# Weights and zero tile moved ahead, experts before shared in the last batch, stores by tile, and new orders on four engines

## Chip, cores and metric

One Trainium2 chip, all 8 cores; each core runs the same program on its own 4 of the 32 batches, with no exchange between cores. The metric is device microseconds of the slowest core. The kernel before takes 184.74 us (median of 3 runs, 184.41 to 185.25).

## What is computed

A gated cross-attention block followed by a mixture-of-experts block, in float32. For each batch, `x` is 256 rows by 256 features and the context is 77 rows by 128:

```python
x = x + tanh(g_xattn) * xattn(layernorm(x), ctx, ctx)   # 16 heads of 16, q/k/v/o projections with biases, softmax
x = x + tanh(g_ffn) * ffn(layernorm(x))
# ffn: shared expert of width 256 (silu(x Wg) * (x Wu)) Wd, plus 8 experts of width 128,
# router softmax over 8, the top 2 keep their probability as coefficient, the others get 0
routed = einsum('eth,te->th', (silu(gate) * up) @ experts_down, coef)
```

## The kernel before, in words

The features lie on partitions, the 256 rows of a batch are the free dimension (S), or two tiles of 128 rows on partitions (TPB = 2). Matmul operands that need accuracy are split in a high part rounded to the fast matmul type and a low part (the rest), and each product is three matmuls (`PARTS`). `..._hi` functions run on ScalarE (ACT), `..._lo` functions on VectorE (DVE) or GpSimd (POOL).

Each engine has one order, written out by hand as a list of calls at the end of its block (from L471, L631, L840 and L941). Each call waits on counting semaphores and runs in the order of its list: a waiting call holds all that stands behind it on its engine.

Attention of batch b: `norm_stats`, `inv_std1`, `norm`, `turn_x` (transposes to PSUM `ps_a`), `x_out`, `queries`, `queries_hi`/`queries_lo`, then eight steps `scores(b, s)` (PE) -> `maxima` (DVE) -> `exps` (ACT), two PSUM banks `ps_s` deep; `turn_p` transposes the probabilities, `probs_out` (ACT for part 0, DVE for parts 1 and 2) copies them out, `attend(b, t)` multiplies them with `vbd`, the values of all four batches spread block by block. `vbd` is zeroed by `values_zero` (L902, POOL) and filled once by `spread_values` (L218): after `values_out(0)` and `values_out(1)` (L509) SP issues 12 small SBUF to SBUF DMAs, and only then loads batches 2 and 3 and the last three pieces of the ffn weights. `attend(0, 0)` waits for all of them. Then `normalise`, `turn_o`, `attended_out`, `out_proj`, `residual`.

The ffn of batch b: `norm2_stats`, `inv_std2`, `norm2`, `turn_x2`, `x2_hi`, `x2_lo`; then ten chunks m = 0 to 9 of 128 columns, of which 0 and 1 are the shared expert and 2 to 9 the experts. A chunk is `gate_up` (12 matmuls, PE L444), `gate_tanh` (ACT), `gate` and `hidden` (DVE), for an expert `weighted` (POOL L928, times its coefficients), `hidden_hi` (ACT L611), `hidden_lo` (POOL L933), `down` (6 matmuls, PE L466, adding up in `ps_d`). `hf` and `h2` have HBUF = 3 buffers, so `hidden` of chunk n waits for `hidden_lo` of chunk n - 3 and `hidden_hi` for `down` of n - 3. `gate_up` of chunk n waits for `hidden` of n - 2. `route`, `top2`, `coefs`, `turn_coefs`, `coefs_out` make the coefficients; `spread_coefs` (SP) writes them to DRAM and reads them back over all partitions (L252, L261). `add_up(b)` (L810) adds `ps_d` to the rows, and `store(b)` (L266) writes them.

The weights are split once, in six pieces: `weights_hi(n)` on ACT (L621), `weights_lo(0)` on DVE, `weights_lo(1)` to `(5)` on POOL (L938).

At the start `keep_warm(48)` (L307) runs matmuls on a tile of zeros `nought` that DVE's `invariants` writes (L818), behind `norm_stats(0)`.

## Time and profile before

| | before |
|---|---|
| median of 3 runs | 184.74 us |
| the profiled execution | 184.46 us |
| its slowest core (5), first to last instruction | 182.3 us |
| the other seven cores | 179.8 to 181.2 us (granted clock 0.986 to 1.000; core 5: 0.981) |
| PE busy | 163.6 us, 90% of the span |
| POOL, DVE, ACT busy | 110.9, 99.1, 99.0 us |

PE is TensorE's matmuls and PEld its weight loads; SPq is SyncE issuing DMAs. Times are from the start of the span of core 5. "Granted clock" is the share of TensorE's full 2.4 GHz, 0.50 being 1.2 GHz. A line number stands for a function above.

### The profile page before, as it was taken

Reading aid. Unit: us, or ns where it says so; the run is one execution under the profiler, and the core shown is the slowest. Engines: PE = TensorE matmul, PEld = TensorE weight load, DVE = VectorE, ACT = ScalarE, POOL = GpSimd, SP = SyncE. Lnnn points to the kernel's source line nnn. Section 1 sums busy time; section 2 is a strip of 40 time slices with the busy share of each in tenths; the row PEclk is TensorE's granted clock in tenths of the full one; section 3 lists DMA queues with packets and bytes.
Section 4 is the critical chain, followed back from the end, with each engine's and each line's share of the span. In section 5 each row is a group of like instructions: output and inputs, shape, how many; then the busy total and the mean of one; then the engine's idle time right before and its main releaser. Section 6 shows DMA issues by size and latency. Waiting matters only on the chain.

```text
span 182.3 us, 3698 instructions; the slowest of 8 cores (179.8 to 182.3 us)
## 1 busy us (share of the span) xinstructions
PE 163.6 (90%) x1244; PEld 155.9 (86%) x1244; DVE 99.1 (54%) x292; ACT 99.0 (54%) x298; POOL 110.9 (61%) x144
## 2 busy tenths in 40 slices
PE   0998757877896999999999999999999999999982
...
GB/s 105 246 317 162 31 39 184 349 24 0 4 0 0 45 191 2 0 5 2 0 52 240 1 0 4 2 0 4 222 11 36 25 2 234 0 12 46 4 0 58
DMA packets 6093, 12.11 MB, mean 66 GB/s; under 512 B 693, under 2 KB 3900, under 8 KB 5564
## 3 DMA queue, kind: packets, MB, share of 16 engines
...
## 4 chain that ended last, share of the span: by engine, by line
PE 72%; DVE 7%; ACT 6%; SPq 5%; issue 5%; DMA 3%; POOL 2%; ACTq 0%; DVEq 0%; POOLq 0%
PE ps_gu L444 26%; PE ps_d L466 12%; PE ps_c L376 11%; SPq L228 5%; PE ps_c L395 4%; PE ps_s L344 3%; PE ps_a L315 3%; PE ps_d L307 3%; PE ps_b L363 3%; DMA x<-in_x 1%; POOL h L933 1%; PE ps_a L407 1%; POOL hf L928 1%; ACT qs L548 1%; DMA vbd<-vn 1%
## 5 line engine op out<-in xcount | busy, mean ns | idle before, releaser
L933 POOL TENSOR_TENSOR h<-hf,h 128x256 fp32r<-128x256 f32 x40 | 29.1, 736 | 25.0 <-ACT h L611 24.9
L444 PE MATMUL ps_gu<-x2T,wg 128*128 128x256 f32 x240 | 36.4, 287 | 0.3 <-issue 0.3
L444 PE MATMUL ps_gu<-x2T,wu 128*128 128x256 f32 x240 | 35.3, 282 | 0.0
L466 PE MATMUL ps_d<-wd,h 128*128 128x256 f32 x240 | 34.0, 285 | 0.5 <-POOL h L933 0.4
L444 PEld LDWEIGHTS ps_gu<-x2T,wg 128*128 128x128 f32 x240 | 31.6, 188 | 0.7 <-issue 0.5
L558 ACT ACTIVATE pr<-ps_s,mx 128x77 f32<-128x77 f32 x128 | 30.8, 349 | 2.5 <-DVE mx L702 2.4
L444 PEld LDWEIGHTS ps_gu<-x2T,wu 128*128 128x128 f32 x240 | 31.6, 188 | 0.0
L466 PEld LDWEIGHTS ps_d<-wd,h 128*128 128x128 f32 x240 | 30.6, 189 | 0.9 <-ACT h L611 0.8
L928 POOL TENSOR_TENSOR hf<-hf,ffn_whole 128x256 f32<-128x256 f32 x32 | 23.3, 736 | 8.3 <-DVE hf L803 6.3
L376 PE MATMUL ps_c<-vbd,pT 128*128 128x136 f32 (+1 forms) x160 | 22.9, 303 | 4.7 <-DMA vbd<-vn 3.0
L376 PEld LDWEIGHTS ps_c<-vbd,pT 128*128 128x128 f32 (+1 forms) x160 | 21.7, 209 | 5.7 <-issue 3.2
L911 POOL TENSOR_TENSOR kbd<-kt,consts 128x616 fp32r<-128x616 f32 x16 | 19.4, 1225 | 8.8 <-DVE kt L686 4.7
L596 ACT ACTIVATE ffn_whole<-ps_gu 128x256 f32<-128x256 f32 x31 | 12.0, 387 | 22.1 <-PE ps_gu L444 22.1
L795 DVE SCALAR_TENSOR_TENSOR ffn_whole<-ffn_whole,ps_gu 128x256 f32<-128x256 f32 x31 | 13.0, 419 | 19.9 <-ACT ffn_whole L596 19.6
L803 DVE TENSOR_TENSOR hf<-ps_gu,ffn_whole 128x256 f32<-128x256 f32 x40 | 16.8, 422 | 11.1 <-POOL ffn_whole L920 9.4
L611 ACT CAST h<-hf 128x256 fp32r<-128x256 f32 x40 | 16.3, 412 | 11.9 <-POOL hf L928 8.8
L702 DVE TENSOR_REDUCE mx<-ps_s 128x4 f32<-128x308 f32 x32 | 14.7, 473 | 7.4 <-PE ps_s L344 7.2
L344 PE MATMUL ps_s<-kbd,qs 128*128 128x308 f32 x64 | 15.8, 342 | 1.5 <-ACT pr L558 1.5
L548 ACT ACTIVATE qs<-ps_a,consts 64x256 fp32r<-64x256 f32 x16 | 7.5, 467 | 9.4 <-PE ps_a L315 8.9
L344 PEld LDWEIGHTS ps_s<-kbd,qs 128*128 128x128 f32 x64 | 10.1, 194 | 2.5 <-DVE qs L695 1.7
L920 POOL TENSOR_TENSOR ffn_whole<-ffn_whole 128x256 f32<-128x256 f32 x9 | 6.6, 734 | 5.8 <-ACT ffn_whole L601 5.8
L938 POOL TENSOR_TENSOR wu<-ffn_whole,wu 128x1280 fp32r<-128x1280 f32 x2 | 5.9, 2934 | 6.6 <-ACT wu L621 6.6
...
## 6 DMA issues: line engine op xcount, KB each, us to landing
ffn_whole<-coef_scratch SPq DMA_DIRECT2D x4, 1024.0 KB, 5.3
...
x<-in_x SPq DMA_DIRECT2D x4, 256.0 KB, 3.2
out<-x SPq DMA_DIRECT2D x4, 256.0 KB, 2.9
wk<-in_wk SPq DMA_DIRECT2D x1, 256.0 KB, 4.5
wq<-in_wq SPq DMA_DIRECT2D x1, 256.0 KB, 4.9
```

Of the source, the lines that this page charges most:

```text
L344: last = mm(ps_s[:, s % 2, 0:HALF], qs[:, g, t * P:(t + 1) * P], kbd[:, n, g], start=(n == 0), stop=(n == 1))
L376: last = mm(ps_c[:, m * VW:(m + 1) * VW], pT[0:rows, t, at], vbd[0:rows, i, :, m, b], start=(i == 0), stop=(i == NB - 1))
L444: last = mm(ps_gu[:, n_ch % 2, at:at + S], w2[:, w, k, m * P:(m + 1) * P], x2T[:, b % 2, a, k], start=(n == 0), stop=(n == 3 * KD - 1))
L466: last = mm(ps_d[:, t * D:(t + 1) * D], h2[:, n_ch % HBUF, a, t * P:(t + 1) * P], wd[:, w, m], start=(m == 0 and n == 0 and t == 0), stop= ...
L558: last = nc.scalar.activation(pr[:, t, m, at:at + LK], ps_s[:, s % 2, j * LK:(j + 1) * LK], ACT.Exp, bias=mx[:, s, j:j + 1])
L611: nc.scalar.copy(h2[:, n_ch % HBUF, 0], hf[:, n_ch % HBUF]).then_inc(f_hhi, 1)
L702: V.tensor_reduce(mx[:, s], ps_s[:, s % 2, 0:HALF].rearrange("p (j k) -> p j k", j=HPS), AX.X, ALU.max, negate=True).then_inc(a_mx, 1)
L795: V.scalar_tensor_tensor(sg[:, c], th[:, c], 1.0, ps_gu[:, c, 0:S], ALU.add, ALU.mult).then_inc(f_sg_dve, 1)
L803: V.tensor_tensor(hf[:, n_ch % HBUF], ps_gu[:, c, S:2 * S], sg[:, c], ALU.mult).then_inc(f_h, 1)
L911: G.tensor_tensor(kbd[:, :, g].rearrange("p n (j k) -> p n j k", j=HG), kt[:, b, :, g].unsqueeze(2).broadcast_to([P, 2, HG, LK]), key_mask ...
L928: G.tensor_tensor(v, v, coef_rows[b % 2][:, m - NSH], ALU.mult).then_inc(f_hc, 1)
L933: G.tensor_tensor(h2[:, n_ch % HBUF, 1], hf[:, n_ch % HBUF], f32(h2[:, n_ch % HBUF, 0]), ALU.subtract).then_inc(f_hlo, 1)
```

## The change

- `invariants()` runs ahead of the wait for the first load, so `nought` is written first; `keep_warm` runs 42 matmuls, not 48.
- The load of `wv` is issued ahead of `wq`; `keys(2)` and `values(1)` run earlier on PE, and `values_out(1)` ahead of the queries on ACT.
- In batch 3 the chunks run in the order experts, shared (`column_of`): the last two chunks need no coefficient.
- For these two chunks `hidden_lo` runs on DVE (`lo_on_dve`), with its own semaphore (`halved`).
- `add_up` works on one tile of 128 rows; in batch 3 the second tile adds up in a bank of `ps_s` (`d_cols`), each tile has its own signal (`f_ylast`) and its own store.
- All four orders are written anew.

The diff, cut; the order lists are shown where the prediction speaks of them, new lines alone:

```diff
+def column_of(b, m):
+    return (m + NSH) % NCH if b == B - 1 else m
+
+
+def lo_on_dve(n_ch):
+    return n_ch >= NCH * B - NSH
+
+
...
+        def d_cols(b, t):
+            return ps_s[:, 0, 0:D] if b == B - 1 and t else ps_d[:, t * D:(t + 1) * D]
+
...
+        def halved(n_ch):
+
+            on_dve = [lo_on_dve(n) for n in range(n_ch + 1)]
+            return (f_hlo_dve, sum(on_dve)) if on_dve[-1] else (f_hlo, n_ch + 1 - sum(on_dve))
...
+            sp.dma_start(wv[:], wv_in).then_inc(l_wv, 16)
             sp.dma_start(wq[:], wq_in).then_inc(l_wq, 16)
-            sp.dma_start(wv[:], wv_in).then_inc(l_wv, 16)
...
             def store(b):
-                sp.wait_ge(f_acc, b + 1)
-                sp.dma_start(out[b].rearrange("(t p) d -> p t d", p=P), x1[:, b]).then_inc(st_out, 16)
+                if b < B - 1:
+                    sp.wait_ge(f_acc, TPB * (b + 1))
+                    sp.dma_start(out[b].rearrange("(t p) d -> p t d", p=P), x1[:, b]).then_inc(st_out, 16)
+                else:
+                    for t in range(TPB):
+                        sp.wait_ge(f_acc, TPB * b + t + 1)
+                        sp.dma_start(out[b, t * P:(t + 1) * P], x1[:, b, t]).then_inc(st_out, 16)
 
             spread_coefs(0)
             for b in range(B):
                 if b + 1 < B:
                     spread_coefs(b + 1)
                 store(b)
-            sp.wait_ge(st_out, 16 * B)
+            sp.wait_ge(st_out, 16 * (B - 1 + TPB))
...
+                c = column_of(b, m)
                 for w2, at in ((wg, 0), (wu, S)):
                     n = 0
                     for k in range(KD):
                         for a, w in PARTS:
-                            last = mm(ps_gu[:, n_ch % 2, at:at + S], w2[:, w, k, m * P:(m + 1) * P], x2T[:, b % 2, a, k],
+                            last = mm(ps_gu[:, n_ch % 2, at:at + S], w2[:, w, k, c * P:(c + 1) * P], x2T[:, b % 2, a, k],
                                       start=(n == 0), stop=(n == 3 * KD - 1))
                             n += 1
...
+                pe.wait_ge(*halved(n_ch))
...
                 if m == 0 and b > 0:
-                    pe.wait_ge(f_acc, b)
+                    pe.wait_ge(f_acc, TPB * b)
+                if m == 0 and b == B - 1:
+                    pe.wait_ge(a_exp, NSTEP * B)
                 for t in range(TPB):
                     for n, (a, w) in enumerate(PARTS):
-                        last = mm(ps_d[:, t * D:(t + 1) * D], h2[:, n_ch % HBUF, a, t * P:(t + 1) * P], wd[:, w, m],
-                                  start=(m == 0 and n == 0 and t == 0), stop=(m == NCH - 1 and n == 2),
+                        last = mm(d_cols(b, t), h2[:, n_ch % HBUF, a, t * P:(t + 1) * P], wd[:, w, column_of(b, m)],
+                                  start=(m == 0 and n == 0 and (t == 0 or b == B - 1)), stop=(m == NCH - 1 and n == 2),
                                   skip_group_check=True)
-                last.then_inc(f_y, 1)
-
-            keep_warm(48); keys(0); keys(1); turn_x(0); values(0); keys(2); queries(0); keys(3); values(1)
-            scores(0, 0); scores(0, 1); bias_through_wo(); scores(0, 2); scores(0, 3); turn_x(1); turn_p(0, 0, 0)
+                    if n_ch == NCH * B - 1:
+                        last.then_inc(f_ylast, 1)
+                if n_ch < NCH * B - 1:
+                    last.then_inc(f_y, 1)
+
+            keep_warm(42); keys(0); keys(1); keys(2); turn_x(0); values(0); values(1); queries(0); keys(3)
+            scores(0, 0); scores(0, 1); bias_through_wo(); scores(0, 2); scores(0, 3); turn_p(0, 0, 0); turn_x(1)
...
+            scores(1, 5); turn_p(1, 0, 1); turn_p(1, 0, 2); attend(1, 0); turn_x2(0); scores(1, 6); scores(1, 7)
+            turn_p(1, 1, 0); gate_up(0, 0); gate_up(0, 1); turn_p(1, 1, 1); turn_p(1, 1, 2); route(0)
+            gate_up(0, 2); attend(1, 1); turn_coefs(0); down(0, 0); turn_x(2); gate_up(0, 3); queries(2)
+            turn_o(1); gate_up(0, 4); scores(2, 0); scores(2, 1); out_proj(1); scores(2, 2); down(0, 1)
+            gate_up(0, 5); scores(2, 3); scores(2, 4); turn_p(2, 0, 0); gate_up(0, 6); down(0, 2); turn_p(2, 0, 1)
...
+            gate_up(3, 2); down(2, 8); down(2, 9); gate_up(3, 3); gate_up(3, 4); down(3, 0); gate_up(3, 5)
+            down(3, 1); down(3, 2); gate_up(3, 6); gate_up(3, 7); down(3, 3); gate_up(3, 8); down(3, 4)
+            gate_up(3, 9); down(3, 5); down(3, 6); down(3, 7); down(3, 8); down(3, 9)
...
+                if column_of(b, m) < NSH:
                     act.wait_ge(f_h, n_ch + 1)
                 else:
-                    act.wait_ge(f_hc, E * b + m - NSH + 1)
+                    act.wait_ge(f_hc, E * b + column_of(b, m) - NSH + 1)
...
+            norm(0); keys_hi(0); keys_hi(1); keys_hi(2); values_out(0); values_out(1); queries_hi(0, 0)
+            gains_tanh(); queries_hi(0, 1); wr_hi(); keys_hi(3); queries_hi(0, 2); queries_hi(0, 3); exps(0, 0)
             exps(0, 1); norm(1); exps(0, 2); exps(0, 3); probs_out(0, 0); exps(0, 4); exps(0, 5); weights_hi(0)
...
+            attended_out(0); exps(1, 2); exps(1, 3); weights_hi(3); probs_out(1, 0); weights_hi(4); exps(1, 4)
+            norm2(0); exps(1, 5); x2_hi(0); exps(1, 6); exps(1, 7); probs_out(1, 1); gate_tanh(0, 0)
+            gate_tanh(0, 1); gate_tanh(0, 2); route_exp(0); hidden_hi(0, 0); weights_hi(5); hidden_hi(0, 1)
+            coefs_out(0); gate_tanh(0, 3); queries_hi(2, 0); queries_hi(2, 1); queries_hi(2, 2); attended_out(1)
...
+            hidden_hi(3, 4); gate_tanh(3, 7); hidden_hi(3, 5); hidden_hi(3, 6); hidden_hi(3, 7); gate_tanh(3, 8)
+            gate_tanh(3, 9); hidden_hi(3, 8); hidden_hi(3, 9)
...
+            def invariants():
+                V.memset(nought[:], 0.0).then_inc(w_nought, 1)
+                V.memset(eps[:], EPS).then_inc(w_zero, 1)
+                V.memset(half_neg[:], -0.5).then_inc(w_zero, 1)
+                V.memset(minus[:], -1.0).then_inc(w_zero, 1)
+
             def norm_stats(b):
+                if b == 0:
+                    invariants()
...
-                    dve.wait_ge(f_hlo, n_ch - HBUF + 1)
+                    dve.wait_ge(*halved(n_ch - HBUF))
...
+            def hidden_lo(b, m):
+                n_ch = NCH * b + m
+                dve.wait_ge(f_hhi, n_ch + 1)
+                V.tensor_tensor(h2[:, n_ch % HBUF, 1], hf[:, n_ch % HBUF], f32(h2[:, n_ch % HBUF, 0]), ALU.subtract
+                                ).then_inc(f_hlo_dve, 1)
+
+            def add_up(b, t):
+                if b < B - 1:
+                    dve.wait_ge(f_y, NCH * (b + 1))
+                else:
+                    dve.wait_ge(f_ylast, t + 1)
                 if b == 0:
                     dve.wait_ge(w_half, 1)
-                rows = x1[:, b].rearrange("p a b -> p (a b)")
-                V.scalar_tensor_tensor(rows, ps_d[:], gains[:, 2:3], rows, ALU.mult, ALU.add).then_inc(f_acc, 1)
+                V.scalar_tensor_tensor(x1[:, b, t], d_cols(b, t), gains[:, 2:3], x1[:, b, t], ALU.mult, ALU.add
+                                       ).then_inc(f_acc, 1)
...
+            norm_stats(0); keys_lo(0); bv_spread(); x_out(0); keys_lo(1); ones(); norm_stats(1); keys_lo(2)
+            queries_lo(0, 0); queries_lo(0, 1); maxima(0, 0); keys_lo(3); maxima(0, 1); queries_lo(0, 2)
+            queries_lo(0, 3); maxima(0, 2); maxima(0, 3); x_out(1); maxima(0, 4); maxima(0, 5); probs_out(0, 0, 1)
+            probs_out(0, 0, 2); maxima(0, 6); maxima(0, 7); queries_lo(1, 0); bias_gained(); norm_stats(2)
+            normalise(0, 0); maxima(1, 0); queries_lo(1, 1); probs_out(0, 1, 1); probs_out(0, 1, 2)
+            queries_lo(1, 2); weights_lo(0); maxima(1, 1); normalise(0, 1); queries_lo(1, 3); maxima(1, 2)
+            maxima(1, 3); residual(0); norm2_stats(0); probs_out(1, 0, 1); probs_out(1, 0, 2); maxima(1, 4)
...
+            hidden(0, 0); probs_out(1, 1, 1); gate(0, 1); probs_out(1, 1, 2); top2(0); coefs(0); gate(0, 2)
+            hidden(0, 1); normalise(1, 1); x_out(2); hidden(0, 2); queries_lo(2, 0); queries_lo(2, 1)
...
+            gate(3, 9); hidden(3, 9); hidden_lo(3, 8); hidden_lo(3, 9); add_up(3, 0); add_up(3, 1)
...
-                G.tensor_tensor(v, v, coef_rows[b % 2][:, m - NSH], ALU.mult).then_inc(f_hc, 1)
+                G.tensor_tensor(v, v, coef_rows[b % 2][:, column_of(b, m) - NSH], ALU.mult).then_inc(f_hc, 1)
...
+            values_zero(); inv_std1(0); keys_spread(0, 0); keys_spread(0, 1); inv_std1(1); keys_spread(0, 2)
+            keys_spread(0, 3); keys_spread(1, 0); keys_spread(1, 1); keys_spread(1, 2); biased(0); inv_std1(2)
+            keys_spread(1, 3); weights_lo(1); weights_lo(2); keys_spread(2, 0); inv_std2(0); biased(1)
+            weights_lo(3); keys_spread(2, 1); wr_lo(); weights_lo(4); keys_spread(2, 2); keys_spread(2, 3)
+            hidden_lo(0, 0); gate(0, 3); inv_std1(3); hidden_lo(0, 1); weighted(0, 2); weighted(0, 3)
+            weighted(0, 4); hidden_lo(0, 2); inv_std2(1); hidden_lo(0, 3); weighted(0, 5); hidden_lo(0, 4)
+            gate(0, 6); weights_lo(5); hidden_lo(0, 5); weighted(0, 6); biased(2); hidden_lo(0, 6); weighted(0, 7)
...
+            hidden_lo(2, 9); weighted(3, 0); weighted(3, 1); hidden_lo(3, 0); weighted(3, 2); hidden_lo(3, 1)
+            hidden_lo(3, 2); weighted(3, 3); weighted(3, 4); hidden_lo(3, 3); weighted(3, 5); hidden_lo(3, 4)
+            weighted(3, 6); weighted(3, 7); hidden_lo(3, 5); hidden_lo(3, 6); hidden_lo(3, 7)
```

## Rows read from the trace of the kernel before

**Rows 1.** The page, part 2: busy tenths of PE in 40 slices of 4.6 us.
```profile
PE   0998757877896999999999999999999999999982
```

**Rows 2.** Stretches of core 5: us, busy of PE, granted clock, DMA share, GB/s.
```profile
0.00:9.72 9.72, 5.11 (x49) 1.00 0.70 184
...
17.40:28.40 11.00, 5.89 (x34) 1.00 0.13 35
28.40:42.80 14.40, 12.85 (x80) 0.88 0.49 172
42.80:60.60 17.80, 14.48 (x115) 1.00 0.00 1
60.00:64.00 4.00, 3.84 (x19) 0.57 0.21 68
60.60:173.50 112.90, 112.74 (x898) 0.98 0.14 46
```

**Rows 3.** Timeline to 10 us: start, us, engine, line, operation; in brackets idle before.
```profile
4.61 5.11 PE L307 MATMUL ps_d<-nought 128*128 128x128 bf16 x48 [4.61 <-DVE nought L818]
...
6.84 1.09 ACT L524 ACTIVATE xh<-x,shift,rstd 128x256 f32<-128x256 f32 x2 [4.82 <-POOL shift L882]
```

**Rows 4.** DMA issues: KB each, median us from issue to landing.
```profile
ffn_whole<-coef_scratch SPq DMA_DIRECT2D x4, 1024.0 KB, 5.3
...
wk<-in_wk SPq DMA_DIRECT2D x1, 256.0 KB, 4.5
```

**Rows 5.** Groups of core 7, 10 to 12 us: busy us, mean ns of one.
```profile
L323 PE MATMUL ps_s<-cT,wk 128*128 128x308 f32 x4 | 1.7, 552 | 0.0
```

**Rows 6.** The same group of core 5, 9 to 12 us.
```profile
L323 PE MATMUL ps_s<-cT,wk 128*128 128x308 f32 x4 | 1.3, 436 | 0.0
```

**Rows 7.** Timeline 17 to 33 us of core 5.
```profile
17.39 9.55 SPq L228 DMA_DIRECT2D vbd<-vn  x12
17.39 1.83 ACT L558 ACTIVATE pr<-ps_s,mx 128x77 f32<-128x77 f32 x8
...
24.50 0.91 PE L344 MATMUL ps_s<-kbd,qs 128*128 128x308 f32 x4
...
28.42 1.93 PE L376 MATMUL ps_c<-vbd,pT 128*128 128x136 f32 x13 [3.01 <-DMA vbd<-vn]
...
32.83 0.59 ACT L567 COPY pT<-ps_b 128x512 f32<-128x512 f32 x1 [3.79 <-PE ps_b L363]
```

**Rows 8.** The chain that ended last: start, us, what, number of instructions.
```profile
28.42 3.52 PE ps_c L376 x20
...
34.90 2.61 PE ps_c L376 x20
...
42.87 1.26 ACT wg L621
...
168.63 1.45 PE ps_gu L444 x12
```

**Rows 9.** Timeline 49 to 60 us.
```profile
49.32 0.95 PE L444 MATMUL ps_gu<-x2T,wg 128*128 128x256 f32 x6 [0.32 <-issue]
...
57.97 1.26 POOL L894 TENSOR_TENSOR x<-x,bo_gained 128x512 f32<-128x512 f32 x1
58.14 1.12 DVE L789 TENSOR_TENSOR coef<-ex,einv 128x16 f32<-128x16 f32 x1
...
59.31 0.38 PE L452 MATMUL ps_a<-consts,coef 128*8 128x128 f32 x2 [1.73 <-DVE coef L789]
```

**Rows 10.** Timeline at 146 us: the coefficients of batch 3.
```profile
146.58 0.18 DVE L789 TENSOR_TENSOR coef<-ex,einv 128x16 f32<-128x16 f32 x1
```

**Rows 11.** Timeline after 173 us.
```profile
173.50 3.28 PE L466 MATMUL ps_d<-wd,h 128*128 128x256 f32 x24
...
177.22 1.67 PE L466 MATMUL ps_d<-wd,h 128*128 128x256 f32 x12 [0.43 <-POOL h L933]
...
178.92 0.75 DVE L810 SCALAR_TENSOR_TENSOR x<-ps_d,gains,x 128x512 f32<-128x512 f32 x1 [3.92 <-PE ps_d L466]
```

More of the change, by code:

```diff
@@ L475, in _ @@
-            attend(0, 1); scores(1, 2); scores(1, 3); turn_o(0); out_proj(0); scores(1, 4); turn_p(1, 0, 0)
-            scores(1, 5); turn_p(1, 0, 1); turn_p(1, 0, 2); attend(1, 0); turn_x2(0); scores(1, 6)
-            turn_p(1, 1, 0); scores(1, 7); gate_up(0, 0); gate_up(0, 1); route(0); gate_up(0, 2); gate_up(0, 3)
-            turn_p(1, 1, 1); turn_p(1, 1, 2); down(0, 0); turn_coefs(0); down(0, 1); attend(1, 1); turn_x(2)
-            gate_up(0, 4); turn_o(1); gate_up(0, 5); out_proj(1); queries(2); gate_up(0, 6); scores(2, 0)
```

166 lines of the change are left out of this document (63 added, 103 removed).

## The prediction, written before the changed kernel was run

> **What bounds the kernel now.** I read the slices first [rows 1]: PE is at nine tenths or more from the 14th slice, about 60 us, to the last but one; before that it has holes. The stretches put sizes on it [rows 2]: from 60.60 to 173.50 PE is busy 112.74 of 112.90 us. So no reordering there can gain anything beyond 0.2 us, it can only lose. What can be won lies before 60 us and behind 173.5. The holes: 4.6 us until the zero tile is written, then 5.1 us of warm-up that compute nothing [rows 3]; 11.00 − 5.89 = 5.1 us from 17.40 to 28.40; 14.40 − 12.85 = 1.6 us up to 42.80; 17.80 − 14.48 = 3.3 us up to 60.60. The waits name the causes: `attend(0, 0)` starts at 28.42, 3.0 us late, on the last of 12 spreading DMAs, whose first was issued at 17.39 [rows 7], and `turn_coefs(0)` starts at 59.31, 1.73 us late, on the coefficients [rows 9].
>
> **The clock.** In the rows of the clock, 28.40 to 42.80 has a mean of 0.88 and 60.60 to 173.50 one of 0.98 [rows 2]; TensorE falls to 1.2 GHz behind the holes at 25 to 28 and 57 to 59 us. The price is seen in `attend`: 20 matmuls take 3.52 us at 28.42 and 2.61 us at 34.90 [rows 8]. From 60.00 to 64.00 the mean is 0.57: (1 − 0.57) · 4 = 1.7 us of work lost [rows 2]. The other cores, which have at most the first slow stretch, end at 179.8 to 181.2 us by the table, core 5 at 182.3.
>
> **Head.** With the zero tile first, the warm-up starts at about 0.9 us in place of 4.61 and lasts 42 · 5.11 / 48 = 4.5 us, to 5.4. `wk` is issued at 2.19 and lands 4.5 later [rows 4], at 6.7; there the keys start, in place of 9.6. `xh` is there at 6.84 + 1.09 = 7.93 [rows 3]: it hangs on the load of x and on GpSimd's memset of `vbd`, which nothing moves. Three keys take 1.6 us, so `turn_x(0)` runs at 8.3, in place of 10.65: 2.3 us. ACT has `keys_hi`, both `values_out` and then the queries in its list; it gives 0.3 back. I take **−2.0** for the first `exps`, 15.4 in place of 17.39 [rows 7]. `wv` ahead of `wq` costs `wq` some 0.5 us; `queries(0)` waits for `xT` until 10, so it is hidden.
>
> **The spreading of values.** It starts behind `values_out(1)`, which now follows `values_out(0)` directly: at 11.4 in place of 17.39. It takes 28.42 − 17.39 = 11.0 us, so it lands at 22.4. `attend(0, 0)` stands behind `scores(0, 7)`, done before at 24.50 + 0.91 = 25.4, now 2.0 earlier, at 23.4. The wait is gone, with 1.0 us to spare, and attention of batch 0 goes on 5.0 us earlier. What is late next is ACT: at 32.83 it had been idle for 3.79 us [rows 7], and it had been full for the 11 us before. With the idle time gone it gives its successors 3.8 us; but one more weight piece (`weights_hi(4)`, 1.26 us [rows 8]) now stands ahead of `norm2(0)`, of which 1.0 us lies on the path. So **−2.8** more, and `gate_up(0, 0)` at 49.32 − 4.8 = 44.5. Loads of batches 2 and 3 and of the last three weight pieces stand behind the spreading on SP and come some 6 us earlier too; `norm_stats(2)`, now at 25 us on DVE, needs the first of them at 24.
>
> **Coefficients of batch 0.** Before, 59.31 − 49.32 = 10.0 us lie between `gate_up(0, 0)` and `turn_coefs(0)`. Now PE has three `gate_up` (1.45 each [rows 8]), `route`, two transposes and `attend(1, 1)` there; DVE has `top2` and `coefs` behind `route`. I count 8.9 us: **−1.1**. Behind it I see a new wait. On ACT, `coefs_out(0)` stands behind `hidden_hi(0, 1)`, and this waits for `hidden(0, 1)`, which DVE now does only after `coefs(0)` and `gate(0, 2)`. `turn_x(2)` on PE waits for `coefs_out(0)`, and `gate_up(0, 3)` is queued behind it. `down(0, 0)` covers 0.7 us, **+1.2** stay. The slow stretch at 60 to 64 us goes with the long hole: **−1.7**. From there PE is full in either order. In batch 3 the coefficients are wanted two chunks earlier. They land 5.3 us after the issue [rows 4], some 7 after `turn_coefs(3)`; PE has 11.5 us of work from there to `down(3, 0)`, and POOL two `weighted` and a `hidden_lo` between, of some 0.7 each (512 columns cost 1.26 [rows 9]). That is hidden, with about 2 us to spare.
>
> **Tail.** Before, the last `gate_up` ends at 173.50 and PE ends at 178.89 [rows 11]: 5.39 us for six `down` of 0.72 plus 0.17 of pipeline, 4.5 us; 0.9 us are waits for the chain POOL, ACT, POOL of the last two chunks. These now have no `weighted`, and their low part is made on DVE. Step by step from the end T of the last `gate_up`, with 0.4 for 256 columns on DVE (half of 0.75 [rows 11]) and on ACT (512 columns: 0.59 [rows 7]): tanh, `gate`, `hidden` to T + 1.3, high part at T + 2.0 (it waits for `down(3, 6)`), low part until T + 2.5; `down(3, 9)` is due at T + 2.9. No wait: **−0.9**. The last `add_up` is 0.42 in place of 0.75 [rows 11], because the other tile is done beside the last three matmuls: **−0.3**. Two stores of half the size: the second is issued 0.1 us after the sum as before; from the issue at 179.70 to the end there are 2.6 us, of which I take **−0.1**.
>
> `hidden_lo` on DVE has no row. From below, half of the 0.75 us that 512 columns cost [rows 11], 0.4; from above, 1.1, if GpSimd holds it up as it does `coef`: this took 1.12 us at 58.14, while POOL worked from 57.97 to 59.23 [rows 9], and 0.18 us in batch 3 [rows 10]. I take 0.4, since POOL's last three operations are done by T + 0.5. With 1.1 for both the tail would lose 1.0 us. The Trainium skill, "SBUF — State Buffer", section "Who interferes with whom", says that a VectorE instruction with two SBUF inputs and a GpSimd instruction that reads SBUF share one port and exclude each other; these rows agree, and by it moving the low part to VectorE buys nothing wherever GpSimd is still busy.
>
> **The sum.** 182.3 − 2.0 − 2.8 − 1.1 + 1.2 − 1.7 − 0.9 − 0.3 − 0.1 = 174.6 for a core with no slow stretch. The slowest of eight has a later load or one slow stretch of 1.7 us: I add 1.2, 175.8. Outside the span lie 184.46 − 182.3 = 2.2 us: **178.0 us**. The profiled execution is 0.3 under the median of 184.74, so that is −3.6%.
>
> **Rivals.**
> A. The clock is low when the keys start. Before, real work followed the warm-up without a gap, 5.1 us after its start; core 7 still ran the keys at 552 ns each [rows 5], core 5 at 436 [rows 6]. Now the warm-up is 4.5 us and 1.3 us of idle follow. If keys, `turn_x(0)`, `values` and half the queries run at 1.2 GHz, the 2.0 us of the head shrink to 0.3: 179.7. The Trainium skill, "TensorE: Matmul & The Clock Gate", Part 1, says that the throttled state is the default and activity releases it; by it the gap speaks for this rival.
> B. ACT and DVE, not the DMAs, bound the front: the new lists put other waits in the place of the old ones (like `turn_x(2)`), and of 4.8 + 1.1 us only the 2.0 of the head and 1 more come through: 178.0 + 2.9 = 180.9, near 181.
> C. Slower than before. TensorE stays at 1.2 GHz through the sparse front, because the holes between `scores` are many. PE's work from 17.40 to 42.80 is 5.9 + 12.9 = 18.8 us [rows 2]; each us of it at half speed costs up to one more, where no hole takes it up. The holes are 5.1 + 1.6 = 6.7 us there, so it decides from 6.7 of gain + 6.7 of holes = 13.4 us of such work; with all 18.8 it gives 178.0 + 12.1 = 190. Against it: from 17.40 to 28.40 PE was busy little more than half and the clock stayed 1.00 [rows 2].
> D. The change does nothing: each wait is replaced by its like, 184 to 185.
> E. Better: no wait at `turn_x(2)` and no slow stretch on any core: 178.0 − 2.4 = 175.6.
>
> **How the numbers follow.** The forecast (176.5 to 179) 0.45; A 0.15, B 0.17, E 0.13, D 0.05, C 0.05. The range goes from E with a little below it, 175.2, to B with its own error and the tail's 1.0, 182.0; C, D and the rest of B's error stay out, under 2 in 10. A difference of about 0.5%, 0.9 us, is what this kernel's measurement can tell from none. Faster by more than that: all but C, D: 0.90; within: 0.05; slower: 0.05.
>
> **What would show it.** `nought` matmuls at 0.9 us; first key at 6.7 and a mean near 436 ns, not 552 or more (A); the last spreading DMA landed before 23.4 and PE not waiting for it; ACT without an idle time over 2 us between 15 and 42 (else B); `gate_up(0, 0)` at 44 to 45, `turn_coefs(0)` at 53 to 54, a wait of about 1 us before `turn_x(2)`; PE without holes from 56 us on; no wait in the last five `down`. I am wrong if PE is under nine tenths after 56 us, if the clock shows more than two slow stretches, or if `weighted(3, 0)` waits so long for its coefficients that `down(3, 0)` stalls.

## The result and the profile after

| | before | after |
|---|---|---|
| median | 184.89 us (184.41 to 185.25, 4 runs) | 177.74 us (176.74 to 178.67, 4 runs) |
| ratio | | 0.9616, 95% interval 0.9567 to 0.9665 |
| the profiled execution | 184.46 us | 177.60 us |
| cores 0 to 7, first to last instruction | 179.8 to 182.3 us | 173.6, 172.0, 173.9, 175.6, 173.6, 172.1, 173.9, 173.2 us |
| PE busy, slowest core | 163.6 us, 90% | 163.1 us, 93% |

The change takes 7.1 us away, 3.8%, against 3.6% foretold. In some executions of any of these kernels the cores of one die show a lower clock and take longer; the run times here and below are medians of the executions without that. PE's busy time is about the same; the holes went. The page after is of core 3, the slowest. Its parts 1, 2 and 6, against [rows 1, 4]:

```profile
PE 163.1 (93%) x1238; PEld 153.6 (87%) x1238; DVE 97.0 (55%) x298; ACT 99.9 (57%) x298; POOL 110.8 (63%) x142
...
PE   7598788877999999999999999999999999999993
...
PEclk9999999999999999999999999999999999999999
...
ffn_whole<-coef_scratch SPq DMA_DIRECT2D x4, 1024.0 KB, 5.5
...
out<-x SPq DMA_DIRECT2D x3, 256.0 KB, 2.2
wk<-in_wk SPq DMA_DIRECT2D x1, 256.0 KB, 5.4
```

The coefficients land 5.5 us after their issue (5.3 before), the load of `wk` 5.4 (4.5 on core 5 before, and 4.4 to 5.8 over all eight cores before). PE is full from the 11th slice, 44 us, where it was the 14th. No slice shows a low clock, though the keys show one, below. Stretches of core 3 (us, busy of PE, granted clock, DMA share, GB/s), the second from `attend(0, 0)` to `gate_up(0, 0)`:

```profile
17.40:26.80 9.40, 7.71 (x42) 1.00 0.17 44
26.80:47.30 20.50, 16.81 (x118) 1.00 0.36 117
47.30:60.60 13.30, 12.84 (x101) 1.00 0.01 2
60.60:166.90 106.30, 106.08 (x864) 1.00 0.14 49
```

The holes are 1.7, 3.7 and 0.5 us, together 5.8; [rows 2] had 5.1, 1.6 and 3.3, together 10.0, but cut at other events. Cut from `attend(0, 0)` to `gate_up(0, 0)`, the kernel before has 3.3 us of holes on core 3, where nothing runs at 1.2 GHz (16.51 us busy of 19.82), so this hole has grown a little, to 3.7, and is the largest left. The head of core 3, its timeline, against [rows 3, 5]:

```profile
0.99 4.66 PE L328 MATMUL ps_d<-nought 128*128 128x128 bf16 x42 [0.99 <-DVE nought L693]
...
7.69 2.39 PE L344 MATMUL ps_s<-cT,wk 128*128 128x308 f32 x4 [2.04 <-DMA wk<-in_wk]
...
10.90 1.06 PE L320 MATMUL ps_a<-consts,xh 128*128 128x128 f32 x4
...
15.21 9.55 SPq L244 DMA_DIRECT2D vbd<-vn  x12
...
19.03 1.83 ACT L585 ACTIVATE pr<-ps_s,mx 128x77 f32<-128x77 f32 x8
...
26.89 2.49 PE L397 MATMUL ps_c<-vbd,pT 128*128 128x136 f32 x20
```

The same of core 1, the fastest:

```profile
7.46 1.27 PE L344 MATMUL ps_s<-cT,wk 128*128 128x308 f32 x4 [1.83 <-DMA wk<-in_wk]
...
9.09 0.60 PE L320 MATMUL ps_a<-consts,xh 128*128 128x128 f32 x4
...
12.07 9.55 SPq L244 DMA_DIRECT2D vbd<-vn  x12
...
15.89 1.84 ACT L585 ACTIVATE pr<-ps_s,mx 128x77 f32<-128x77 f32 x8
```

The values of batch 0, on core 3 and then on core 0:

```profile
11.76 1.91 PE L354 MATMUL ps_b<-wv,cT 128*77 128x256 f32 x4
```

```profile
11.36 1.03 PE L354 MATMUL ps_b<-wv,cT 128*77 128x256 f32 x4
```

Two keys last 1.27 us on cores 1 and 5 and 1.72 to 2.39 us on the other six: there TensorE starts them at 1.2 GHz. On core 0, as slow in the keys as core 3, `turn_x(0)` and `values(0)` are at full speed again; on core 3 they last 1.06 us for 0.60 and 1.91 for 1.03, and that makes it the slowest. Its queries, at 14.40, are at full speed (1.89 us, as on core 1). `attend(0, 0)` starts without a wait, and in 2.49 us, not 3.52 [rows 8]: no core waits for `vbd` any more. Around the coefficients of batch 0 and in the tail of core 3:

```profile
47.32 0.95 PE L466 MATMUL ps_gu<-x2T,wg 128*128 128x256 f32 x6 [0.32 <-issue]
...
55.82 0.38 PE L474 MATMUL ps_a<-consts,coef 128*8 128x128 f32 x2
...
57.27 0.63 PE L320 MATMUL ps_a<-consts,xh 128*128 128x128 f32 x4 [0.36 <-ACT coefT L644]
...
170.42 0.42 DVE L843 TENSOR_TENSOR h<-hf,h 128x256 fp32r<-128x256 f32 x1
...
172.23 0.52 PE L490 MATMUL ps_s<-wd,h 128*128 128x256 f32 x3
172.44 0.48 DVE L853 SCALAR_TENSOR_TENSOR x<-ps_d,gains,x 128x256 f32<-128x256 f32 x1 [0.88 <-PE ps_d L490]
172.84 0.47 DVE L853 SCALAR_TENSOR_TENSOR x<-ps_s,gains,x 128x256 f32<-128x256 f32 x1
172.95 0.81 SPq L287 DMA_DIRECT2D out<-x  x2
```

Against [rows 9, 11]: the 1.73 us of idle before `turn_coefs(0)` are gone, a wait of 0.36 us before `turn_x(2)` is new, and no `down` of the tail waits.

### The profile page after: what moved, and what is told of

It is laid out like the page before. It is cut to its first block, busy times and chain, and to the rows that moved or that the text cites. A ratio compares the mean times of both kernels' runs of the same rounds, so it can differ in the third digit from the quotient of the medians.

```text
span 175.6 us, 3693 instructions; the slowest of 8 cores (172.0 to 175.6 us)
## 1 busy us (share of the span) xinstructions
PE 163.1 (93%) x1238; PEld 153.6 (87%) x1238; DVE 97.0 (55%) x298; ACT 99.9 (57%) x298; POOL 110.8 (63%) x142
## 4 chain that ended last, share of the span: by engine, by line
PE 71%; ACT 8%; DMA 8%; DVE 7%; issue 3%; SPq 1%; POOL 0%; DVEq 0%; ACTq 0%; POOLq 0%
PE ps_gu L466 30%; PE ps_d L490 13%; PE ps_c L397 7%; ACT pr L585 4%; DMA ffn_whole<-coef_scratch 4%; PE ps_c L416 3%; DMA wk<-in_wk 3%; PE ps_s L365 3%; PE ps_c L384 2%; PE ps_a L336 2%; PE ps_s L490 2%; PE ps_b L384 2%; ACT qs L575 1%; PE ps_s L344 1%; DVE wg L858 1%
## 5 line engine op out<-in xcount | busy, mean ns | idle before, releaser
L972 POOL TENSOR_TENSOR h<-hf,h 128x256 fp32r<-128x256 f32 x38 | 27.8, 736 | 15.3 <-ACT h L638 15.0
L585 ACT ACTIVATE pr<-ps_s,mx 128x77 f32<-128x77 f32 x128 | 30.8, 338 | 6.9 <-DVE mx L737 6.5
L490 PE MATMUL ps_d<-wd,h 128*128 128x256 f32 x210 | 31.5, 286 | 0.0
L490 PEld LDWEIGHTS ps_d<-wd,h 128*128 128x128 f32 x210 | 27.6, 189 | 0.1
L830 DVE SCALAR_TENSOR_TENSOR ffn_whole<-ffn_whole,ps_gu 128x256 f32<-128x256 f32 x31 | 13.0, 420 | 21.1 <-ACT ffn_whole L623 21.0
L397 PE MATMUL ps_c<-vbd,pT 128*128 128x136 f32 (+1 forms) x160 | 20.1, 279 | 1.5 <-DVE pT L747 1.5
L397 PEld LDWEIGHTS ps_c<-vbd,pT 128*128 128x128 f32 (+1 forms) x160 | 19.2, 189 | 2.0 <-DVE pT L747 2.0
L730 DVE SCALAR_TENSOR_TENSOR qs<-ps_a,consts,qs 64x256 fp32r<-64x256 f32 x16 | 7.7, 483 | 6.8 <-ACT qs L575 6.3
```

The costliest lines, as they stand in the source:

```text
L397: last = mm(ps_c[:, m * VW:(m + 1) * VW], pT[0:rows, t, at], vbd[0:rows, i, :, m, b], start=(i == 0), stop=(i == NB - 1))
L490: last = mm(d_cols(b, t), h2[:, n_ch % HBUF, a, t * P:(t + 1) * P], wd[:, w, column_of(b, m)], start=(m == 0 and n == 0 and (t == 0 or b = ...
L585: last = nc.scalar.activation(pr[:, t, m, at:at + LK], ps_s[:, s % 2, j * LK:(j + 1) * LK], ACT.Exp, bias=mx[:, s, j:j + 1])
L830: V.scalar_tensor_tensor(sg[:, c], th[:, c], 1.0, ps_gu[:, c, 0:S], ALU.add, ALU.mult).then_inc(f_sg_dve, 1)
L972: G.tensor_tensor(h2[:, n_ch % HBUF, 1], hf[:, n_ch % HBUF], f32(h2[:, n_ch % HBUF, 0]), ALU.subtract).then_inc(f_hlo, 1)
```

## Experiments

Each is the kernel after with the edit shown, unless it says otherwise. Times are medians; ratios are to the kernel before, run on the same chip; "from x to y" is over the eight cores.

**How much warm-up.** Two runs change the number, one puts the zero tile back behind `norm_stats(0)`.

```diff
-            keep_warm(42); keys(0); keys(1); keys(2); turn_x(0); values(0); values(1); queries(0); keys(3)
+            keep_warm(68); keys(0); keys(1); keys(2); turn_x(0); values(0); values(1); queries(0); keys(3)
```

> The changed kernel with 68 warm-up matmuls in place of 42. In its trace the warm-up ends at 5.65 us and the keys wait until 7.2 to 7.8 for wk; six of eight cores ran the keys at about 600 ns a matmul, two at 436. Theory (the head is paid by the clock: idle TensorE between warm-up and keys): 68 matmuls last to 8.3 us at 1.2 GHz, all cores run the keys at 430 to 450 ns, gate_up(0, 0) at 44.5 to 45.3 on every core in place of 44.2 to 47.3, spans of 172 to 173.5 on all cores, slowest 173.5, time 175.5 (ratio to before 0.950). Rival (the cores differ by the landing of their loads, not by the clock): spread of the spans stays 3.6 us, and the extra warm-up costs up to 0.5 us: 178.0.

> The changed kernel with 16 warm-up matmuls in place of 42. Theory of the clock: no core is at 2.4 GHz when the keys start; the keys, the turning of x, the values and perhaps the queries run at 1.2 GHz on all cores, the first exps at 18 to 20 us, all spans like the slowest now or worse, 175.5 to 177.5, time 178 to 180. Rival (warm-up does nothing beyond what real work does): spans 172 to 175.6 as now, 177.7.

```diff
-            keep_warm(42); keys(0); keys(1); keys(2); turn_x(0); values(0); values(1); queries(0); keys(3)
+            keep_warm(48); keys(0); keys(1); keys(2); turn_x(0); values(0); values(1); queries(0); keys(3)
...
-                if b == 0:
-                    invariants()
...
+            norm_stats(0); invariants(); keys_lo(0); bv_spread(); x_out(0); keys_lo(1); ones(); norm_stats(1); keys_lo(2)
```

> The changed kernel with the zero tile written behind the first norm statistics again, and 48 warm-up matmuls (this part undone alone). Theory: warm-up from 4.6 to 9.7 us, no idle time behind it, so the clock is at 2.4 GHz from the first or second key; keys at 9.7, first exps at 18.0, gate_up(0, 0) at about 46.8 on all cores; that is 2.3 later than the best cores now and no later than the slowest, so time 177 to 177.7: this part of the change is worth 0 to 0.5 us as it stands. Rival (my forecast taken literally: the head is worth 2.0 us): 179.7.

| | time | ratio | two keys: start, duration | first `exps` |
|---|---|---|---|---|
| 68 warm-ups | 176.13 | 0.9536 (0.9501 to 0.9572) | 6.65 to 7.96, all 1.27 | 15.07 to 16.39 |
| 42 (after) | 177.74 | 0.9616 (0.9567 to 0.9665) | 7.12 to 7.84, 1.27 on two cores | 15.89 to 19.03 |
| 16 | 177.91 | 0.9607 (0.9575 to 0.9638) | 7.38 to 8.14, all 2.39 | 17.37 to 19.27 |
| zero tile late, 48 | 178.19 | 0.9606 (0.9555 to 0.9658) | 9.57 to 10.27, 1.26 to 1.68 | 17.97 to 19.00 |

The timeline of core 3 with 68:

```profile
0.99 5.65 PE L328 MATMUL ps_d<-nought 128*128 128x128 bf16 x68 [0.99 <-DVE nought L693]
7.58 1.27 PE L344 MATMUL ps_s<-cT,wk 128*128 128x308 f32 x4 [0.94 <-DMA wk<-in_wk]
```

And with 16:

```profile
0.99 1.89 PE L328 MATMUL ps_d<-nought 128*128 128x128 bf16 x16 [0.99 <-DVE nought L693]
7.82 2.39 PE L344 MATMUL ps_s<-cT,wk 128*128 128x308 f32 x4 [4.94 <-DMA wk<-in_wk]
```

The zero tile put ahead, with 42 warm-ups, gains nothing that can be measured in the time: 2 us earlier keys are paid back by keys, `turn_x(0)` and `values(0)` at 1.2 GHz on the slowest core. 16 warm-ups do as well, though all eight cores then run the keys at 1.2 GHz; the 178 to 180 us expected did not come. With 68 every core runs the keys at 2.4 GHz and the gain comes through, 1.6 us by the medians; the intervals of the two ratios just touch.

A second slow stretch hides in two of these runs. With 68 warm-ups, `out_proj(0)` lasts 3.50 us on core 3 and 3.56 on core 5, the two slowest, and 1.99 on the other six; with the zero tile late it lasts 3.48 to 3.57 us on cores 0, 5 and 6, the three slowest there. It cost each some 1.5 us. In the kernel after no core shows it in its profile. So the slowest core of the run with the late zero tile is not set by the head alone. Core 3 with 68, then core 5 with the zero tile late:

```profile
34.95 3.50 PE L416 MATMUL ps_c<-wo,oT 128*128 128x256 f32 x8 [0.76 <-ACT oT L600]
```

```profile
37.97 3.57 PE L416 MATMUL ps_c<-wo,oT 128*128 128x256 f32 x8 [0.77 <-ACT oT L600]
```

**Values late again.** The three edits to the values taken back, all else as after.

```diff
-            sp.dma_start(wv[:], wv_in).then_inc(l_wv, 16)
             sp.dma_start(wq[:], wq_in).then_inc(l_wq, 16)
+            sp.dma_start(wv[:], wv_in).then_inc(l_wv, 16)
...
+            keep_warm(42); keys(0); keys(1); keys(2); turn_x(0); values(0); queries(0); keys(3); values(1)
...
+            norm(0); keys_hi(0); keys_hi(1); keys_hi(2); values_out(0); queries_hi(0, 0)
+            gains_tanh(); queries_hi(0, 1); wr_hi(); keys_hi(3); queries_hi(0, 2); queries_hi(0, 3); values_out(1); exps(0, 0)
```

> The changed kernel with wv behind wq, values(1) behind keys(3) and its copy just ahead of the first exps again (this part undone alone). Theory: spreading DMAs start at 17 us on the faster cores and land 11 us later, at 28; attend(0, 0) waits for them 3.5 to 4 us on PE, ACT goes idle behind it, gate_up(0, 0) about 4 us later, time 181 to 182. Rival (ACT bound, attend(0, 0) not on the path): no more than 1 us lost, 178.7.

185.43 us, ratio 1.0024 (1.0005 to 1.0044): the whole gain of the change is gone, about twice the loss that the theory foretold with 181 to 182 us. Core 6, the slowest: waits of PE (in total, times, longest), then its timeline, then stretches.

```profile
PE ps_c L397 <- DMA vbd<-vn: 2.9, 1, 2.9
PE ps_s L365 <- ACT pr L585: 2.6, 5, 1.4
PE ps_b L406 <- DVE on L759: 2.0, 1, 2.0
```

```profile
30.57 4.04 PE L397 MATMUL ps_c<-vbd,pT 128*128 128x136 f32 x20 [2.92 <-DMA vbd<-vn]
...
37.37 2.90 POOL L977 TENSOR_TENSOR wu<-ffn_whole,wu 128x1280 fp32r<-128x1280 f32 x1 [1.45 <-ACT wu L648]
...
37.87 3.75 DVE L858 TENSOR_TENSOR wg<-ffn_whole,wg 128x1280 fp32r<-128x1280 f32 x1
40.23 4.15 POOL L977 TENSOR_TENSOR wd<-ffn_whole,wd 128x1280 fp32r<-128x1280 f32 x1
44.51 3.24 PE L416 MATMUL ps_c<-wo,oT 128*128 128x256 f32 x8 [0.76 <-ACT oT L600]
```

```profile
30.00:34.00 4.00, 3.43 (x19) 0.68 0.61 142
...
42.00:46.00 4.00, 2.56 (x11) 0.89 0.00 0
46.00:50.00 4.00, 3.96 (x19) 0.69 0.00 0
```

The wait for `vbd` is 2.9 us, but from `attend(0, 0)` to `gate_up(0, 0)` it is 24.4 to 26.4 us where the kernel after needs 20.4. So under these orders the late spreading brings three costs more: TensorE at 1.2 GHz behind the wait (`attend` 4.04 for 2.49, `out_proj` 3.24 for 2.0); the loads behind the spreading on SP are late; and `weights_lo(0)` on DVE meets those of POOL and lasts 3.75 us (2.08 after), with `normalise(0, 1)` queued behind it, for which `turn_o` waits 2.0 us. In the kernel before, `attend(0, 0)` waited as well, 2.0 to 3.0 us, and from it to `gate_up(0, 0)` it took only 19.8 to 21.3 us. One difference stands in the lists: DVE did `weights_lo(0)` earlier there, at 25.95 us on core 5, in 1.48 us and before the values had landed. No run moves it alone. So the loss here is that of late values under the new orders, and more than they cost in the kernel before.

**The same, with the wait filled.** To split the clock from the rest, 56 warm-up matmuls fill that wait.

```diff
-            attend(0, 0); scores(1, 0); turn_p(0, 1, 0); turn_p(0, 1, 1); turn_p(0, 1, 2); scores(1, 1)
+            keep_warm(56); attend(0, 0); scores(1, 0); turn_p(0, 1, 0); turn_p(0, 1, 1); turn_p(0, 1, 2); scores(1, 1)
```

> The kernel after with queries and values in their old order (the values matmuls and their spreading DMAs late again), and 56 warm-up matmuls put on TensorE straight ahead of attend(0,0), where it waited 2.9 us for vbd. They fill that wait at 0.055 us each (3.1 us) and delay nothing by more than 0.2 us. Theory 1, the idle wait lets the granted clock fall and the clock is what makes attend(0,0) last 3.96 to 4.87 us instead of 2.49 and out_proj 3.24 instead of 2.01: with the wait filled, attend(0,0) lasts 2.5 us, out_proj about 2.0, the clock stays at .99 to 1.0 through the first 50 us, and the time is 185.6 - 1.5 - 1.2 = about 183. Theory 2, the long waits for pr and for pT (ScalarE and VectorE late because the spreading DMAs and the low parts collide) cost it, and the clock only follows: attend(0,0) shorter by at most 0.5 us, gate_up(0,0) still at 24 us or more behind attend(0,0), time 185 to 186.

183.79 us, ratio 0.9969 (0.9938 to 0.9999). Core 1 (span 175.5 us), then core 0 (182.5 us):

```profile
26.24 2.57 PE L397 MATMUL ps_c<-vbd,pT 128*128 128x136 f32 x20
...
38.58 1.99 PE L416 MATMUL ps_c<-wo,oT 128*128 128x256 f32 x8 [0.76 <-ACT oT L600]
```

```profile
30.56 2.57 PE L397 MATMUL ps_c<-vbd,pT 128*128 128x136 f32 x20 [0.54 <-DMA vbd<-vn]
36.83 4.25 PE L397 MATMUL ps_c<-vbd,pT 128*128 128x136 f32 x20 [0.50 <-DVE pT L747]
```

`attend(0, 0)` lasts 2.55 to 2.57 us on every core: its 4 us were the clock. On core 1 nothing in batch 0 went slow, and `attend(0, 0)` to `gate_up(0, 0)` is 21.7 us, where core 1 of the run before needs 26.4. On cores 0 and 5 the clock falls at the next holes instead, and `attend(0, 1)` takes 4.25 us; `out_proj(0)` is slow on five cores (2.73 to 3.63 us). The 1.3 us above the 20.4 of the kernel after are left for ACT, DVE and the loads. The first theory holds for the groups whose wait was filled, but the slowest core shows little of it; neither foretold that the low clock moves on to a later group.

**Only the head edits on the kernel before.** Zero tile first, `wv` ahead of `wq`, both values ahead of the queries; every other order, and the tail, as before.

```diff
-            keep_warm(48); keys(0); keys(1); turn_x(0); values(0); keys(2); queries(0); keys(3); values(1)
+            keep_warm(48); keys(0); keys(1); turn_x(0); values(0); values(1); keys(2); queries(0); keys(3)
...
-            queries_hi(0, 1); keys_hi(3); queries_hi(0, 2); queries_hi(0, 3); values_out(1); exps(0, 0)
+            queries_hi(0, 1); keys_hi(3); queries_hi(0, 2); queries_hi(0, 3); exps(0, 0)
...
+            invariants(); norm_stats(0); keys_lo(0); x_out(0); keys_lo(1); bv_spread(); keys_lo(2); ones()
```

> The kernel before with the zero tile first, wv ahead of wq, and values(1) and its copy right behind values(0); all other orders as before, 48 warm-up matmuls. Theory (the values were the bound, and the new orders are needed only to use it): spreading lands 4 to 5 us earlier, attend(0, 0) does not wait, gate_up(0, 0) at 45.5 to 47, but the wait for the coefficients of 1.7 us at 57 us and the tail stay: 179.5 to 181, ratio 0.970 to 0.978. Rival (the new orders carry the gain): over 183.

180.78 us (180.42 to 181.2), ratio 0.9814 (0.9709 to 0.9919): a gain of 0.8 to 2.9%, by the median about half of the change's 3.8%, but too wide to say how much. The stretches of the traces say more. From the first `exps` to `gate_up(0, 0)` it takes 28.3 us on every core, the same as after, where the kernel before takes 30.8 to 32.4. So in this stretch the earlier values give the whole gain, 2.5 us, and up to 1.5 more on cores that had `attend(0, 0)` at 1.2 GHz; the new orders add nothing there. From `gate_up(0, 0)` to `turn_coefs(0)` it takes 9.98 to 10.00 us, after 8.26 to 8.50; core 0:

```profile
54.83 0.38 PE L452 MATMUL ps_a<-consts,coef 128*8 128x128 f32 x2 [1.74 <-DVE coef L789]
```

**The tail, in three parts.** Low parts back on POOL:

```diff
 def lo_on_dve(n_ch):
-    return n_ch >= NCH * B - NSH
+    return False
...
+            gate(3, 9); hidden(3, 9); add_up(3, 0); add_up(3, 1)
...
+            weighted(3, 6); weighted(3, 7); hidden_lo(3, 5); hidden_lo(3, 6); hidden_lo(3, 7); hidden_lo(3, 8); hidden_lo(3, 9)
```

> The changed kernel with the low parts of the last two chunks on GpSimd again. Read on each core: time from the end of the last gate_up to the end of the span, 6.4 us in the changed kernel (169.17 to 175.6 on core 3), with no wait among the last five down. Theory: GpSimd is free by then (its three last operations end 0.5 us behind the last gate_up), so its 0.74 in place of DVE's 0.42 moves the low part of the last chunk from T + 2.4 to T + 2.8 against 2.86 when down(3, 9) is due: 0 to 0.2 us lost. Rival (the move to DVE is what wins the tail): 0.9 us lost.

That, and the chunks of batch 3 in the old order, the coefficients wanted by the last ones:

```diff
-    return (m + NSH) % NCH if b == B - 1 else m
+    return m
...
+            hidden_lo(2, 9); hidden_lo(3, 0); weighted(3, 2); hidden_lo(3, 1)
...
+            weighted(3, 6); hidden_lo(3, 5); weighted(3, 7); hidden_lo(3, 6); weighted(3, 8); hidden_lo(3, 7)
+            weighted(3, 9); hidden_lo(3, 8); hidden_lo(3, 9)
```

> The changed kernel with shared chunks first in batch 3 and the low parts on GpSimd, as before; adding up and storing by tiles stay. Theory: the chain GpSimd, ACT, GpSimd of the last two chunks returns, down(3, 8) or down(3, 9) waits 0.9 to 1.5 us, 7.3 to 7.9 us from the last gate_up to the end. Rival (order of chunks hidden, the last five down cover it): 6.4 us still.

One store, behind both sums:

```diff
-                    for t in range(TPB):
-                        sp.wait_ge(f_acc, TPB * b + t + 1)
-                        sp.dma_start(out[b, t * P:(t + 1) * P], x1[:, b, t]).then_inc(st_out, 16)
+                    sp.wait_ge(f_acc, TPB * (b + 1))
+                    sp.dma_start(out[b].rearrange("(t p) d -> p t d", p=P), x1[:, b]).then_inc(st_out, 16)
```

> The changed kernel with one store of 256 KB for batch 3 behind both tiles' sums. Theory: issue is at the same time as the second of the two now; 256 KB in place of 128 KB behind it land 0.1 to 0.5 us later. Rival (the store costs a fixed time whatever its size, or two stores delay one another): no difference, or 0.1 us faster.

These have one time each, 178.23, 178.51 and 178.47 us, and their heads differ by more than the effect. So I read only the time from the end of the last `gate_up` to the end of the span, over the eight cores: 6.39 to 6.41 us after; 6.64 to 6.66 with the low parts on POOL; 7.75 to 8.06 with the old order too, of which this is the cause, the last two `down` groups that wait:

```profile
170.12 0.59 PE L490 MATMUL ps_d<-wd,h 128*128 128x256 f32 x3 [0.47 <-POOL h L972]
...
171.50 0.59 PE L490 MATMUL ps_d<-wd,h 128*128 128x256 f32 x3 [0.44 <-POOL h L972]
```

6.74 to 6.76 us with one store. The order of chunks carries the tail, some 1.1 us beyond the low part; the low part on DVE gives 0.2 to 0.3 and the split store 0.3. No run takes the adding up by tiles back alone.

**Better kernels.** With 68 warm-ups, the coefficients' copy ahead of what held it up on ACT:

```diff
-            gate_tanh(0, 1); gate_tanh(0, 2); route_exp(0); hidden_hi(0, 0); weights_hi(5); hidden_hi(0, 1)
-            coefs_out(0); gate_tanh(0, 3); queries_hi(2, 0); queries_hi(2, 1); queries_hi(2, 2); attended_out(1)
+            gate_tanh(0, 1); gate_tanh(0, 2); route_exp(0); hidden_hi(0, 0); coefs_out(0); weights_hi(5); hidden_hi(0, 1)
+            gate_tanh(0, 3); queries_hi(2, 0); queries_hi(2, 1); queries_hi(2, 2); attended_out(1)
```

> The kernel after with 68 warm-up matmuls in place of 42, and coefs_out(0) moved on ScalarE ahead of weights_hi(5) and hidden_hi(0,1). Theory, the wait of 0.4 us ahead of turn_x(2) is the coefficients' copy queued behind those two: the wait for coefT is gone, turn_coefs(0) starts straight behind its predecessor and the time is that of 68 warm-ups less 0.4, so 175.7. Rival, weights_hi(5) and hidden_hi(0,1) then come 0.4 us later and down(0) or gate_up waits for them as long: 176.1 as with 68 warm-ups alone.

175.16 us (175.08 to 175.53), ratio 0.9505 (0.9453 to 0.9557); no core waits before `turn_x(2)`. The interval overlaps with that of 68 warm-ups alone, so its worth in the time is not shown. In the traces it is: from `turn_coefs(0)` to the end of the last `gate_up` seven cores take 112.34 us and one 112.50, where with 68 warm-ups alone they take 112.83 to 112.87. Then the load of `wk` issued first:

```diff
-            sp.dma_start(consts[:], consts_in).then_inc(l_consts, 16)
-            sp.dma_start(cT[:].rearrange("p b k -> p (b k)"), ctx_in).then_inc(l_c, 16)
             sp.dma_start(wk[:].rearrange("p g c -> p (g c)"), wk_in).then_inc(l_wk, 16)
+            sp.dma_start(cT[:].rearrange("p b k -> p (b k)"), ctx_in).then_inc(l_c, 16)
+            sp.dma_start(consts[:], consts_in).then_inc(l_consts, 16)
```

> As the one before, and SP issues the load of wk first, then the context and the constants. Theory, keys wait for wk, which lands 5.4 us behind its issue and is issued third: with it first, its landing and the keys come 0.5 to 0.9 us earlier unless the 68 warm-ups now end later than it, and turn_x(0) then waits for the loads of x, which landed at 7.9 us. Expected 175.3 if the head moves by 0.4 us on all cores. Rival, the 68 warm-ups (end at 6.6 to 7.9 us) and the spread of landing times between cores set the start, and nothing moves: 175.7.

174.50 us (173.39 to 174.98), ratio 0.9452 (0.9408 to 0.9496), again an interval that overlaps with the one before. The keys start at 6.34 to 7.40 us in place of 7.22 to 8.01; on six cores they now start as the 68 warm-ups end, on cores 0 and 3 when the context lands, as `wk` had landed at 4.2 to 5.6 us. `gate_up(0, 0)` starts at 43.2 to 44.1 on six cores and at 45.4 and 45.6 on cores 0 and 3, the slowest. Core 3:

```profile
34.78 3.46 PE L416 MATMUL ps_c<-wo,oT 128*128 128x256 f32 x8 [0.76 <-ACT oT L600]
```

A slow stretch again, behind a row of holes of 0.4 to 0.8 us. The last run fills five of them, by 43 warm-up matmuls:

```diff
+            attend(0, 0); scores(1, 0); turn_p(0, 1, 0); keep_warm(9); turn_p(0, 1, 1); turn_p(0, 1, 2); scores(1, 1)
+            keep_warm(7); attend(0, 1); scores(1, 2); keep_warm(4); turn_o(0); scores(1, 3); keep_warm(11); out_proj(0); scores(1, 4); turn_p(1, 0, 0)
+            scores(1, 5); turn_p(1, 0, 1); turn_p(1, 0, 2); keep_warm(12); attend(1, 0); turn_x2(0); scores(1, 6); scores(1, 7)
```

> The kernel with 68 warm-up matmuls, the coefficients' copy moved on ScalarE and wk loaded first, and in it 43 more warm-up matmuls on TensorE in five holes between 26 and 41 us: 9 ahead of turn_p(0,1,1), 7 ahead of attend(0,1), 4 ahead of turn_o(0), 11 ahead of out_proj(0), 12 ahead of attend(1,0), each some 0.1 us shorter than the wait there (0.64, 0.53, 0.38, 0.76, 0.74 to 0.94 us). Theory 1, these holes are what lets the granted clock fall on cores 0 and 3, where out_proj(0) lasts 3.46 and 3.68 us against 2.0 elsewhere: with them filled out_proj(0) is 2.0 on every core, gate_up(0,0) of the slowest core comes at 44.0 in place of 45.6, and the time is 174.5 - 1.6 = 172.9. Rival, the fall does not hang on these holes, or the added matmuls hold the work behind them up by 0.1 us each: cores 0 and 3, or others, keep a slow stretch of 1.6 us, and the time is 174.5 to 175.

```profile
33.84 0.79 PE L328 MATMUL ps_d<-nought 128*128 128x128 bf16 x11
34.76 1.99 PE L416 MATMUL ps_c<-wo,oT 128*128 128x256 f32 x8
```

`out_proj(0)` lasts 1.99 us on every core, `gate_up(0, 0)` starts at 43.1 to 44.3, and the time is 173.36 us (173.21 to 173.48), ratio 0.9401 (0.9368 to 0.9434), with the eight cores within 1.2 us of each other. Filling holes with useless matmuls gave 1.1 us by the medians (0.5% by the ratios, whose intervals overlap) and took most of the spread between runs away: 173.39 to 174.98 us became 173.21 to 173.48. The clocks say it more plainly. Of the 48 core spans of the six runs before, five in four runs have a mean granted clock of 0.99 or less; of the 48 here none is below 0.997. This is the fastest kernel of this study, 2.2% under the kernel after by the two ratios (0.9401 / 0.9616 = 0.978).

## Why the prediction was right, and where not

The time came out, 177.74 for 178.0, but by errors that cancel, so the close number is luck: the core with no slow stretch was forecast at 174.6 and measured 172.0 (core 1), and the allowance for the slowest of eight was 1.2 and measured 3.6.

**Head, −2.0: near for two cores, wrong for six.** First `exps` was to be at 15.4; cores 1 and 5 have 15.89 and 16.25, core 3 19.03, which is 1.6 later than core 5 had before. Over the eight cores the mean went from 17.6 to 17.4 us: of 2.0 us, 0.2 came. Of core 3's 3.6 us, 1.0 is `wk`: I took core 5's landing time of 4.5 us [rows 4] for all, while it is 5.4 on core 3 after, and 4.4 to 5.8 on the cores before. 1.6 are between keys and `turn_x(0)` (3.21 us, on core 1 1.63) and the last 1.0 between that and `exps` (8.13 for 7.1), which hold the rest of the stretch at 1.2 GHz. So rival A, to which I gave 0.15, is what happens on the slowest core. It was priced at 1.7 us and costs 2.9 there against core 1 (1.6 and 1.3), so it takes all of the head's gain and more; it did not bring 179.7 because the later terms were better than forecast. The Trainium skill, "TensorE: Matmul & The Clock Gate", Part 1, says that the throttled state is the default and activity releases it; the rows with 16, 42 and 68 warm-ups agree (keys all slow, mixed, all fast). By it the count of warm-ups should have been set by the landing of `wk`, not cut from 48 to 42.

**Spreading and ACT, −2.8 (3.8 of idle ACT less 1.0): the mechanism right, the size 0.8 short.** From `exps` to `attend(0, 0)` 7.9 us (forecast 8.0), no wait for `vbd`, and from there to `gate_up(0, 0)` 20.4 (forecast 21.1). ACT has no idle time over 1.2 us on any core between 15 and 42 us, as I wanted to see. What the sum left out is the clock behind the wait: `attend(0, 0)` lasts 2.49 us for 3.52 on core 5 before. The run with the head edits alone shows that the earlier values carry this stretch; the run with late values shows what the wait can draw behind it under the new orders, clock, late loads and a collision of DVE and POOL.

**Coefficients, −1.1: a little better, −1.5 to −1.7** (8.3 to 8.5 us for 8.9), since `attend(1, 1)` covers `coefs` fully. **Wait before `turn_x(2)`, +1.2: there, for the reason given, but mis-sized: 0.36.** Moving the copy on ACT shows the mechanism. **Slow stretch at 60 to 64, −1.7: gone**; the clock is 1.00 from 47.30 on.

**Tail, −1.3 in all: −1.5**, and in the parts foretold: order of chunks first, low part and stores small. (From the last `gate_up` to the end it is 8.6 us before and 6.4 after, but one `down` of 0.7 now stands ahead of that `gate_up`.) The low part on DVE lasted 0.42 and 0.43 us, the lower bound: POOL was done by then. Where POOL is busy, DVE operations are still stretched, 1.15 and 0.76 us for the two `ex` of batch 0 on core 3, as the rule of the Trainium skill, "SBUF — State Buffer", section "Who interferes with whom", has it.

**What the sum missed.** Behind `turn_coefs(0)` I foretold 121.2 us and core 1 has 119.3. Of the 1.9, 0.8 are the wait, 0.2 the tail, 0.6 is PE work that the new order does ahead of `turn_coefs` (in the stretch from there to the end of the last `gate_up` PE is busy 112.50 us for 112.39 on cores 1 and 3 before, while a `down` of 0.72 moved into it), and 0.3 small holes that were there before (112.72 less 112.39). I had shortened one stretch and not taken the moved `attend` out of the next: a sum by stretches must move the work along.

**For the slowest, +1.2: 3.6.** I thought of a late load or one slow stretch. The late load came on every core: keys start at 7.12 to 7.84 us, not at 6.7, and core 3's 7.69 lies among the others. What sets core 3 apart is that its slow stretch lasts until `values(0)` is done. Rival B did not come true, and C neither: in the kernel after the sparse stretches from 17.40 us on show 1.00, and `attend(0, 0)` and `out_proj(0)` last 2.49 and 1.99 us on every core. But C's mechanism, the clock falling among the holes of the front, is what the slow `out_proj(0)` of the later runs shows, at 1.5 us and not at 12. D is out.
